# A counting round in another order: the next thresholds' transposes in bf16, side work behind the tallies, masks and most final counts behind the Signs

## What was changed

Every threshold now exists as a bf16 copy too (`x_half`), and the transposes read that. `FINAL_SPLIT` says which of the final counts of a round ACT does ahead of the Signs and which behind them. Before, each round issued its four final counts between the Signs. On PE a round now issues transposes, first exponents, two heads of scores, the differences and tallies, then the side work; in a group's last round the next group's first transposes come ahead of the side work. On DVE two of the four `masked` operations come ahead of `place_thresholds`, and the score copies behind it.

```diff
 MIX_LAG = 2
+FINAL_SPLIT = (((0,), (1, 2, 3, 4)), ((5,), (6, 7, 8, 9)), ((10,), (11, 12, 13)), ((14, 15), ()))
 BANKS = 3
...
         sign = sb("sign", [P, SIGNS, 2 * TOK], BF16)
+        x_half = [sb(f"x_half{k}", [P, GT], BF16) for k in range(2)]
         x_rows = sb("x_rows", [M_ROWS, TOK], BF16)
...
         square = sb("square", [P, GT])
-        started = sb("started", [P, GT], BF16)
         above = sb("above", [P, 2, GT], I32)
...
                 pe.wait_ge(s_crd, GUIDES * i + r)
-                by_half = X[slot][:, 0, :].rearrange("p (n j) -> p n j", j=2)
+                by_half = x_half[slot % 2][:].rearrange("p (n j) -> p n j", j=2)
                 for jh in range(2):
-                    ins = nc.tensor.matmul(ps_xt[:, jh * P:jh * P + P], by_half[:, :, jh], ident[:], start=True, stop=True,
+                    ins = nc.tensor.matmul(ps_xt[:, jh * P:jh * P + P], by_half[:, :, jh], identb[:], start=True, stop=True,
                                            tile_position=(0, SPLITS))
...
-            def count_round(b, p, u, g, r, phase, first, second, last, middle):
+            def count_round(b, p, u, g, r, phase, first, second, middle):
...
                 buf = [sign_buffer(phase, r, n) for n in range(GH)]
-                differences(i, u, g, r, 0, bank[0])
-                differences(i, u, g, r, 1, bank[1])
-                if last:
-                    exponent_taken(*last)
-                for n in (2, 3):
-                    differences(i, u, g, r, n, bank[n])
-                    tally(i, slot % 2, r, n - 2, buf[n - 2])
+                of_round = [k for k in range(GH + 2) if k not in (0, 5)]
+
+                def difference(n):
+                    differences(i, u, g, r, n, bank[of_round[n]])
+
+                def counted(n):
+                    tally(i, slot % 2, r, n, buf[n])
+
+                difference(0)
+                difference(1)
                 if first:
-                    exponents(*first, bank[4], False)
+                    exponent_taken(*first)
+                difference(2)
+                counted(0)
+                difference(3)
+                counted(1)
+                if second:
+                    exponents(*second, bank[5], False)
                 if middle:
                     middle()
-                for n in (4, 5):
-                    tally(i, slot % 2, r, n - 2, buf[n - 2])
-                    differences(i, u, g, r, n, bank[n + 1])
-                if first:
-                    exponent_taken(*first)
-                for n in (6, 7):
-                    differences(i, u, g, r, n, bank[n + 1])
-                    tally(i, slot % 2, r, n - 2, buf[n - 2])
+                counted(2)
+                difference(4)
+                counted(3)
+                difference(5)
                 if second:
-                    exponents(*second, bank[9], False)
-                for n in (6, 7):
-                    tally(i, slot % 2, r, n, buf[n])
+                    exponent_taken(*second)
+                difference(6)
+                counted(4)
+                difference(7)
+                for n in (5, 6, 7):
+                    counted(n)
...
                         first, second = lagged(2 * r), lagged(2 * r + 1)
-                        last = None
-                        if mixes and (r or has(-1)):
-                            last = earlier(mb, mp, mu, mg, 2 * r, MIX_LAG + 1, has(-1)) if r else None
-                        if mixes and r == 0 and has(-1):
-                            last = earlier(mb, mp, mu, mg, 0, MIX_LAG + 1, True)
                         middle = None
...
                             middle = lambda: sum_unsure(2 * mb + mg, 16 * (b + 1) + GH * g + 1 if has(1) else 16 * NB)
+                        if r:
+                            if guided:
+                                transpose_thresholds(2 * cb + cg, 2 * cp + cg, r)
+                        if first:
+                            exponents(*first, (phase + r) % BANKS, not guided)
+                        if has(1):
+                            for k in (2 * r, 2 * r + 1):
+                                scores(b + 1, (u + 1) % OPS, g, k, 2 * b + g - 1 if k == 2 and mixes else None)
                         if guided:
-                            count_round(cb, cp, cu, cg, r, phase, first, second, last, middle)
+                            count_round(cb, cp, cu, cg, r, phase, first, second, middle)
                         else:
-                            if first:
-                                exponents(*first, (phase + r + 4) % BANKS, True)
                             if middle:
...
                             if second:
-                                exponents(*second, (phase + r + 9) % BANKS, True)
-
+                                exponents(*second, (phase + r + 5) % BANKS, True)
+
+                        if r == GUIDES - 1 and has(1):
+                            transpose_thresholds(2 * (b + 1) + g, 2 * (1 - p) + g, 0)
                         if has(2) and (g, r) == (0, 0):
...
                             mix(mb, mp, mu, mg, 0)
-                        if r < GUIDES - 1 and guided:
-                            transpose_thresholds(2 * cb + cg, 2 * cp + cg, r + 1)
-                        if r == GUIDES - 1 and has(1):
-                            transpose_thresholds(2 * (b + 1) + g, 2 * (1 - p) + g, 0)
-                        for k in (2 * r + 2, 2 * r + 3):
-                            if k < GH and has(1):
-                                scores(b + 1, (u + 1) % OPS, g, k, 2 * b + g - 1 if k == 2 and mixes else None)
-                            if k >= GH and g == 0 and has(1):
-                                scores(b + 1, (u + 1) % OPS, 1, k - GH)
-                            if k >= GH and g == 1 and has(2):
-                                scores(b + 2, (u + 2) % OPS, 0, k - GH)
...
                 bank = [(phase + r + k) % BANKS for k in range(GH + 2)]
+                of_round = [k for k in range(GH + 2) if k not in (0, 5)]
+                counts = FINAL_SPLIT[r]
                 if i is not None:
                     evacuate_thresholds(i, r)
+                if first:
+                    exps(*first, bank[0])
+                if mixed:
+                    evacuate_mixed(*mixed)
+                if i_final is not None:
+                    for t in counts[0]:
+                        final_counts(i_final, final_slot, t)
                 for n in range(GH):
                     if i is not None:
-                        signs(i, r, n, sign_buffer(phase, r, n), bank[n if n < 4 else n + 1])
-                    if n == 3 and first:
-                        exps(*first, bank[4])
-                    if n == 3 and mixed:
-                        evacuate_mixed(*mixed)
-                    if n == 7 and second:
-                        exps(*second, bank[9])
-                    if n % 2 and i_final is not None:
-                        final_counts(i_final, final_slot, 4 * r + n // 2)
+                        signs(i, r, n, sign_buffer(phase, r, n), bank[of_round[n]])
+                    if n == 3 and second:
+                        exps(*second, bank[5])
...
                             masks_of(2 * mb + mg, 2 * mp + mg, 2 * r + 1)
+                        for t in FINAL_SPLIT[r][1]:
+                            final_counts(2 * b + g, 2 * p + g, t)
                         if has(2) and (g, r) == (0, 0):
...
                 carry(dve)
-                nc.vector.tensor_scalar(started[:], mx[:, slot, :], START, None, ALU.mult)
+                nc.vector.tensor_scalar(x_half[slot % 2][:], mx[:, slot, :], START, None, ALU.mult)
                 nc.vector.memset(A[slot % 2][:], NO_POINT)
...
                 carry(dve)
-                nc.vector.tensor_copy(x[:, 0, :], started[:]).then_inc(s_thr, 1)
+                nc.vector.tensor_copy(x[:, 0, :], x_half[slot % 2][:]).then_inc(s_thr, 1)
...
                 if r == 0:
-                    ins.then_inc(s_thr, 1)
+                    ins.then_inc(s_upd, 1)
+                    yield
+                    dve.wait_ge(s_upd, 3)
+                    nc.vector.tensor_copy(x_half[slot % 2][:], x[:, 0, :]).then_inc(s_thr, 1)
                     dve.sem_clear(s_upd)
...
                 dve.wait_ge(s_upd, 6)
-                ins = nc.vector.copy_predicated(x[:, 0, :], both[:], stepped[:, 1, :])
+                nc.vector.copy_predicated(x[:, 0, :], both[:], stepped[:, 1, :]).then_inc(s_upd, 1)
+                yield
+                dve.wait_ge(s_upd, 7)
                 if r < GUIDES - 1:
-                    ins.then_inc(s_thr, 1)
-                    dve.sem_clear(s_upd)
-                else:
-                    ins.then_inc(s_upd, 1)
-                    yield
-                    dve.wait_ge(s_upd, 7)
-                    dve.sem_clear(s_upd)
-
-
+                    nc.vector.tensor_copy(x_half[slot % 2][:], x[:, 0, :]).then_inc(s_thr, 1)
+                dve.sem_clear(s_upd)
...
```

(21 more changed lines are left out.)

## What the kernel has to compute

```python
def topk_attention(Q, K, V, topk):                 # 32 batches, 16 heads of 16 features, 256 x 256 scores
    scores = einsum('bhqd,bhkd->bhqk', Q, K) / sqrt(d)
    topk_scores, topk_idx = lax.top_k(scores, 64)
    probs = softmax(topk_scores)
    return einsum('bhqk,bhqkd->bhqd', probs, V[topk_idx])

x = x + tanh(g_xattn) * attention(layernorm(x), ctx)   # with q, k, v and output projections
x = x + tanh(g_ffn) * ffn_fp8(layernorm(x))            # quantise to fp8 levels, one 256 x 256 matmul
```

## Baseline

| what | value |
|---|---|
| time, median of 3 (lowest to highest) | 3871.35 us (3870.47 to 3872.51) |
| the profiled execution: time, span | 3867.93 us, 3866.1 us |
| busy share of the span | PE 72%, DVE 67%, ACT 63%, POOL (GpSimd) 24% |
| mean granted TensorE clock | 0.6 of full speed |
| chain of waits, by engine | DVE 30%, PE 26%, ACT 22%, issue 18% |
| one head's exponents on PE, from the timeline | 1967.76 to 1968.77 us, 1.0 us |
| last tally of the batch's last round, then its next `place_thresholds` | 1986.56 us, 1998.43 us |

### One profiled run, no edit

The page is one execution under the profiler, slowest core; times in us unless marked ns, Lnnn a source line. Parts: engine busy times, 40 slices in busy tenths (PEclk is TensorE's granted clock), DMA queues, the critical chain, the costliest instruction groups (busy, mean ns, idle before and its releaser), DMA issues.

```text
span 3866.1 us, 77806 instructions
## 1 busy us (share of the span) xinstructions
PE 2799.0 (72%) x21264; PEld 1643.5 (43%) x21264; DVE 2573.7 (67%) x10537; ACT 2451.0 (63%) x6310; POOL 944.5 (24%) x1172
## 2 busy tenths in 40 slices
PE   3577767777767777776777777777777677776764
PEld 2344434444444444444444444444444444444432
DVE  2366666767666676767766766766666767667664
ACT  1466666666666666665666666666676566676673
POOL 5121222222212222222222212222222222222102
PEclk8555656556656556566556656565665556565555
DMA  4122221222321222221222222222222222221101
GB/s 71 23 37 40 51 42 36 51 44 42 53 43 36 50 46 42 53 44 35 51 44 42 54 42 40 50 41 44 53 47 45 40 41 51 45 47 30 32 21 39
DMA packets 452002, 168.16 MB, mean 43 GB/s; under 512 B 245617, under 2 KB 451441, under 8 KB 451521
## 3 DMA queue, kind: packets, MB, share of 16 engines
q1 hardware_dynamic: 451136, 162.38, 23.8%
q0 software_dynamic: 384, 0.33, 0.1%
HBM read 102.57 MB, written 59.24 MB: 42 GB/s over the span
## 4 chain that ended last, share of the span: by engine, by line
DVE 30%; PE 26%; ACT 22%; issue 18%; DVEq 1%; DMA 1%; POOL 1%; ACTq 1%; SPq 1%; POOLq 0%
ACT sign L1030 13%; ACT act_junk L1037 6%; PE ps_a L709 5%; PE ps_t L757 5%; DVE qs L1264 5%; PE ps_o L837 4%; PE ps_c L746 4%; DVE score_sb L1240 4%; DVE masked L1340 3%; PE ps_a L849 3%; PE ps_s L735 2%; ACT pT_sb L1057 2%; DVE following L1346 2%; PE ps_c L767 1%; DVE X L1317 1%
## 5 line engine op out<-in xcount | busy, mean ns | idle before, releaser
L1030 ACT ACTIVATE sign<-ps_t 128x512 bf16<-128x512 f32 x2048 | 1124.1, 614 | 671.9 <-PE ps_t L757 671.9
L757 PE MATMUL ps_t<-qs,ks 104*128 104x256 bf16 x4096 | 966.9, 374 | 458.7 <-DVE qs L1264 458.7
L1240 DVE TENSOR_SCALAR_CACHE_REDUCE score_sb<-ps_s 128x256 f32<-128x256 f32 x1024 | 388.8, 417 | 486.7 <-PE ps_s L735 475.8
L767 PE MATMUL ps_c<-ones_b,sign 128*128 128x1 bf16 x8192 | 565.5, 173 | 189.2 <-ACT sign L1030 188.2
L767 PEld LDWEIGHTS ps_c<-ones_b,sign 128*128 128x128 bf16 x8192 | 424.2, 110 | 625.3 <-ACT sign L1030 597.6
L757 PEld LDWEIGHTS ps_t<-qs,ks 104*128 104x128 bf16 x4096 | 356.5, 113 | 645.9 <-DVE qs L1264 558.8
L1037 ACT ACTIVATE act_junk<-score_sb,X 128x256 int8<-128x256 f32 x1024 | 550.2, 537 | 3.2 <-DVE following L1337 3.2
L1340 DVE SCALAR_TENSOR_TENSOR masked<-score_sb,X 128x256 f32<-128x256 f32 x1024 | 539.3, 587 | 12.4 <-DVE x_res L1497 7.5
L1048 ACT ACTIVATE unfit<-score_sb,thr 128x256 bf16<-128x256 f32 x1024 | 445.0, 544 | 67.6 <-DVEq L1444 58.7
L746 PE MATMUL ps_c<-ident,X 128*8 128x128 f32 x1024 | 221.3, 359 | 281.3 <-DVE X L1317 196.1
L789 PE MATMUL ps_t<-dropb,unfit 128*128 128x128 bf16 x2048 | 399.9, 297 | 0.0
(11 more groups left out here) (165 smaller groups left out, 4294.9 us busy)
## 6 DMA issues: line engine op xcount, KB each, us to landing
rows<-q_scr SPq DMA_DIRECT2D x192, 128.0 KB, 5.1
rows<-k_scr SPq DMA_DIRECT2D x192, 128.0 KB, 4.9
o_scr<-o_sb SPq DMA_DIRECT2D x128, 128.0 KB, 4.7
q_scr<-split SPq DMA_DIRECT2D x32, 384.0 KB, 2.7
k_scr<-split SPq DMA_DIRECT2D x32, 384.0 KB, 2.8
x_in<-in_x SPq DMA_DIRECT2D x32, 256.0 KB, 3.8
ctx_sb<-in_ctx SPq DMA_DIRECT2D x32, 256.0 KB, 3.9
v_scr<-proj SPq DMA_DIRECT2D x32, 256.0 KB, 3.0
```

The costliest lines, as they stand in the source:

```text
L757: ins = nc.tensor.matmul(ps_t[:, bank, kc * TOK:(kc + 1) * TOK], ks[u][0:M_ROWS, h, 8 * kc:8 * kc + 8, :].rearrange("d j t -> d (j t)"), q ...
L767: ins = nc.tensor.matmul(ps_cnt[par][:, 2 * n + jh:2 * n + jh + 1], sign[:, buf, kc * TOK + jh * P:kc * TOK + jh * P + P], ones_b[:], star ...
L1030: nc.scalar.activation(sign[:, buf, :], ps_t[:, bank, :], ACT.Sign).then_inc(s_G, 1)
L1240: ins = nc.vector.tensor_scalar(score_sb[:, slot, t, :], ps_s[:, n % 2, jh * TOK:(jh + 1) * TOK], 0.0, None, ALU.add, ALU.max, accum_out=m ...
```

## Timing with the edit

The kernel now needs 7.2% less time.

| kernel | median us | lowest to highest | ratio to before, 95% interval |
|---|---|---|---|
| before | 3870.91 | 3868.18 to 3872.51 | |
| changed | 3591.24 | 3589.51 to 3593.15 | 0.9278 (0.9262 to 0.9294) |

A forecast was written before the change was run, and what follows sets the result against it. No engine is full; each round's serial loop, 14.9 us, sets the pace. Savings of 0.5 + 1.0 + 0.5 = 2.0 us, cut to 1.6 us, times 256 give 410 us: 3871 - 410 = 3461 us, predicted 3460 us, range 3310 to 3690 us.

The forecast's parts named there:

- Signs: Eight Signs on ACT, 5.9 us with three counts among them: counts and masks go behind, 1.0 us saved.
- Start of a round: Update's end to first Sign: bf16 transposes and earlier placing save 0.5 us at low clock, about 1.0 us at high.
- Group boundaries: Two in eight rounds: first transposes no longer behind side work; one boundary loses 3 us, average 0.5 us a round.
- Collisions: Allowance cutting the 2.0 us sum to 1.6 us, as ACT holds about 11 us of work in a 13 us round.
- The other side: DVE 2 us late for updates in its side-work rounds, PE waiting for exponents: 0.3 us more a round, 3950 us; slower 0.09.

## Review

### Why the prediction held, and where its steps did not

The forecast was 3460 us with a range of 3310 to 3690 us, the measured time 3591 us. The direction and the range held; of the 410 us expected, 280 us came.

**Main cause.** In each round ScalarE's eight Signs, on which the serial loop waits, had three final counts among them (a fourth came behind the last Sign). Now no count stands there: five of a group's sixteen stand ahead of the first Sign of a round, eleven behind the masks. The mean time from first Sign to last tally fell from 6.41 to 5.13 us. Most of the moved work fits into the time of the threshold update, where ScalarE had waited for the transposes; the one exception inside a group is the first round of a batch, behind which the move of the thresholds ends 0.8 us later after the transposes' start. Putting the counts alone back among the Signs took 164 us of the 280 us away (3755.0 us), and moving nothing but the counts in the old kernel gave 144 us (3728.0 us). The other 117 us are the reordering of TensorE and VectorE together, with bf16 and with a loss at one group boundary.

In what follows a round is named (g, r): group g and round r of a batch. The forecast added up four terms for a mean round: 1.0 us for the Signs, 0.5 us for the starts of rounds and 0.5 us for the group boundaries, less 0.4 us for collisions. Measured as means over the eight rounds they are 1.28, 0.52 and -0.35 us, less 0.51 us, so 0.94 us instead of 1.6 us.

**Signs: 1.0 us a round expected.** Right in mechanism, a little small: 1.28 us. Of this, 0.14 us is a part that the forecast left out: the copy of the mixed values, 0.28 us in rounds 1 and 3 of a group, left the stretch as well. The size depends on the clock, which the forecast did not say: in the first round of each group, at a granted clock of 0.50, ScalarE now stands idle for 0.49 us between its Signs and the gain is 0.69 us; in the last rounds, at 0.91 and 0.84, it has no idle time and the gain is 1.7 us.

**Start of a round: 0.5 us at the low clock expected, 1.0 us at the high one.** The mean came near, the sizes at the two clocks came the other way round. Transposes, move, placing and the wait for the first Sign together fell from 3.44 to 2.75 us in the six rounds inside a group, and the cast ahead of them takes 0.2 us of that back. At a granted clock of 0.50 (the starts of the third round of each group) 1.2 us were saved, 1.0 us with the cast. At 1.00 (the starts of the fourth) it was 0.45 us, 0.25 us with the cast, as two final counts now stand ahead of the first Sign there, and from placing to that Sign it is 1.8 us instead of 1.2 us (1.2 and 1.5 us with the counts put back among the Signs). The reasons were of unequal weight too. Of the 0.7 us, the move to placing gives 0.78 us (placing is no longer behind two score copies) and the transposes to the move 0.21 us, while the longer wait for the first Sign takes 0.30 us. With f32 transposes put back alone the starts of the rounds lost 2.9 us a batch, 94 us in all, but the kernel only some 35 us, while TensorE's side work ran at a higher granted clock in two rounds and a collision with GpSimd cost less in a third. With the score copies ahead of placing again the kernel took 3893 us, since in TensorE's new order the scores come later than they did.

**Group boundaries: 3 us saved at one of two, 0.5 us as an average over the rounds expected.** This step failed, with its sign. I named the boundary after the value projection (round (1, 3)) as the one that would gain 3 us, because the transposes no longer stand behind that projection. I did not ask what the transposes would wait for themselves. They need VectorE to have read the last tallies, and VectorE came 4.15 us late there. TensorE works in order, so the projection waited with them, and ScalarE's evacuation of the projection is queued ahead of the move of the thresholds. From last tally to placing this boundary went from 8.9 to 12.4 us; the other one fell by 0.7 us. The average over the rounds is 0.35 us lost instead of 0.5 us gained. With the projection put back ahead of these transposes, the rest as changed, the kernel took 3505 us, 87 us less. The 11.9 us that the forecast started from was no typical case either: the stretch that it read (1986.56 to 1998.43) is one of three that took 11.9 to 12.2 us in the kernel before, each at a turn of the program's loop over batches, while the others, but for the last, took 8.6 to 9.3 us.

**Collisions: 0.4 us a round left for them.** The right order of size, but neither the place nor the reason. The reason given was a ScalarE with about 11 us of work in a round; its busy time is 9.8 us a round (2514.9 us in 256), and the collisions were on VectorE. In six rounds of a batch the way from the last tally to the next transposes grew by 4.1 us together, 0.5 us as a mean over eight. Of this 1.2 us is the cast. Beside it 1.1 us is round (0, 1), where VectorE, with more work between placing and update, reaches the tallies 2.07 us after they are ready (1.17 before), 1.35 us is round (1, 1), and 0.45 us is round (0, 2). In round (1, 1) VectorE's first update operation takes 2.29 us instead of 0.18 us while GpSimd copies the queries. Such stretching of the first operation cost 58 us in 34 updates in the changed kernel and 0.4 us in one update before; there the copy began 4.15 us ahead of the last tally, in the median, and one timeline shows it falling on VectorE's masked tiles, which come ahead of the update. Later operations of the update are stretched by about 1 us each in both kernels, 23 times before and 27 times now, in round (0, 1).

**What of it was luck.** The boundary term was off by 0.85 us a round, 218 us in all, more than the whole miss of 130 us. That the time still lies in the range owes to the range's width of 380 us, to Signs that gave 0.28 us a round more, and to 21.6 us at the start of the program, which no term held.

**The other side.** The way to a slower kernel that was named, VectorE late for the update in rounds with its own side work, is real, at 0.1 to 1.0 us more in four rounds, and far from enough to turn the result.

**Open.** Why the kernel with f32 transposes was granted more clock (0.674 against 0.634 in the mean) is not shown. The 21.6 us at the start of the program fit the removal of two heads of scores, which had to wait for the second batch's operands, from ahead of the first transposes. They are there with the counts put back and absent with the counts alone moved, so they belong to the new order of TensorE and VectorE; no run tested them alone. No run has TensorE's old order with VectorE's new one, so what each of the two gives is not separated either.

### What to carry to other kernels

Where a serial loop crosses several engines, look for work that stands on one of them between two steps of the loop and is needed by nobody soon, and put it where that engine waits for the rest of the loop anyway; the gain is the stretch that it left, minus what another engine's lateness already hid. Before an instruction is moved earlier in an in-order queue, ask what it waits for itself: everything behind it inherits that wait, and so does whatever is queued behind the consumer of the work that was passed over. When two engines' orders feed each other (scores and their copies here), move both or neither.

### What the runs showed of the hardware that was not expected

VectorE is not slowed a little beside GpSimd's copies, it waits for their end. A 0.18 us operation took 2.29 us beside a copy of 3.6 us and ended 0.04 us after it, and the first of a pair that takes 0.88 us took 3.70 us beside a copy of 3.87 us (4.10 us for the pair). An operation on 16 elements a partition took 2.08 us instead of 0.16 us. A shorter round moved this from a harmless place onto the path. In the kernel before, the copy fell on the last of four masked tiles, ahead of the update (0.48 us each by the median, 6.17 us together here, of which the last took 3.81 us):

```profile
1951.50 6.17 DVE L1340 SCALAR_TENSOR_TENSOR masked<-score_sb,X 128x256 f32<-128x256 f32 x4
...
1953.60 3.79 POOL L583 COPY qs<-rows 96x4096 bf16<-96x4096 bf16 x1 [0.34 <-POOL split L574]
```

Holding the copy back until a later move of thresholds took it off the update and put it on another operation on the path, for no gain in total (3590.5 against 3591.2 us).
